# Eight score maxima in a row and a new order of work on every engine of a four-layer transformer kernel

### What does this kernel compute?

```python
ada = silu(c) @ w_ada + b_ada                       # shift, scale, gate, twice
h = layernorm(x) * (1 + scale_a) + shift_a          # layer 0: rmsnorm, also of q and k
q, k, v = split(h @ w_qkv + b_qkv)
attn = softmax(einsum('bhnd,bhmd->bhnm', q, k) * HD ** -0.5)
x = x + gate_a * (einsum('bhnm,bhmd->bhnd', attn, v) @ w_proj + b_proj)
h = layernorm(x) * (1 + scale_f) + shift_f
x = x + gate_f * (gelu(h @ w_fc1 + b_fc1) @ w_fc2 + b_fc2)
# the last layer attends over the 16 heads of one token, not over the 128 tokens
```

### What was edited?

The second sequence's raw scores are drawn in the middle of the MLP of the group before, between the down product of sequence 0 and the up product of sequence 1. VectorE then takes all eight maxima of a group in a row and shifts the first queries at once. The down product of sequence 1 moves behind the first shifted scores. All four weighted products of sequence 0 come ahead of the second shifted scores, `up` is cut in its two pieces, the calls of ScalarE and VectorE are ordered anew, and the `hold` transposes of the last group are gone. No arithmetic operation and no size is changed.

```diff
@@ scalar, in the loop over g @@
-                exponentials(g, 0, (0, 1, 2, 3))
-                exponentials(g, 1, (0,))
+                exponentials(g, 0, (0,))
+                exponentials(g, 0, (1,))
+                exponentials(g, 0, (2,))
+                exponentials(g, 0, (3,))
                 copy_o(g, 0)
                 modulated(N, 0)
+                square_heads(N, 0)
+                exponentials(g, 1, (0,))
                 exponentials(g, 1, (1,))
+                pad_heads(N, 0)
+                values(N, 0)
                 copy_oT(g, 0)
-                exponentials(g, 1, (2, 3))
-                for b in range(GB):
-                    square_heads(N, b)
-                    pad_heads(N, b)
-                    values(N, b)
-                for b in range(GB):
-                    guess_roots(N, b)
+                exponentials(g, 1, (2,))
+                exponentials(g, 1, (3,))
+                pad_heads(N, 1)
+                values(N, 1)
+                guess_roots(N, 0)
+                square_heads(N, 1)
+                guess_roots(N, 1)
+                copy_o(g, 1)
                 if g == 0:
                     bend_gates()
-                copy_o(g, 1)
                 queries(N, 0)
+                mixed_values(N, 0)
                 copy_oT(g, 1)
                 queries(N, 1)
-                mixed_values(N, 0)
                 modulated(g, 1)
                 mixed_values(N, 1)
+                first_use("gelu_table", g, GELU[layer_of(g)])
...
-                first_use("gelu_table", g, GELU[layer_of(g)])
@@ vector @@
             maxima_of(0, 0, (0, 1, 2, 3))
+            maxima_of(0, 1, (0, 1, 2, 3))
+            shift_queries(0, 0)
             for g in range(NG):
                 P, N = g - 1, g + 1
-                shift_queries(g, 0)
+                shift_queries(g, 1)
                 residual(P, 1, 0)
                 statistics(N, 0, 0)
-                maxima_of(g, 1, (0, 1, 2, 3))
+                normalise(N, 0, 0)
                 residual(P, 1, 1)
-                statistics(N, 0, 1)
-                shift_queries(g, 1)
...
-                normalise(N, 0, 0)
+                statistics(N, 0, 1)
                 normalise(N, 0, 1)
+                modulated(N, 0)
                 divide(g, 0)
-                modulated(N, 0)
...
                 maxima_of(N, 0, (0,))
+                maxima_of(N, 0, (1,))
                 normalise(g, 1, 1)
-                maxima_of(N, 0, (1,))
+                maxima_of(N, 0, (2,))
                 modulated(g, 1)
-                maxima_of(N, 0, (2, 3))
+                maxima_of(N, 0, (3,))
+                maxima_of(N, 1, (0,))
+                maxima_of(N, 1, (1,))
+                maxima_of(N, 1, (2,))
+                maxima_of(N, 1, (3,))
+                shift_queries(N, 0)
@@ tensor @@
             scores(0, 0)
...
+            scores(0, 1)
             flip_max(0, 0)
             for g in range(NG):
                 P, N = g - 1, g + 1
-                scores(g, 1)
...
+                flip_max(g, 1)
...
+                shifted_scores(g, 0)
                 down(P, 1)
-                shifted_scores(g, 0)
-                flip_max(g, 1)
-                weighted_values(g, 0, (0, 1))
+                weighted_values(g, 0, (0,))
+                weighted_values(g, 0, (1,))
+                weighted_values(g, 0, (2,))
+                weighted_values(g, 0, (3,))
                 shifted_scores(g, 1)
-                weighted_values(g, 0, (2, 3))
                 flip_rows(N, 0, 0)
                 flip_rows(N, 0, 1)
-                hold(g, 5)
                 o_to_tokens(g, 0)
                 queries_keys_values(N, 0)
-                hold(g, 9)
                 flip_o(g, 0)
                 queries_keys_values(N, 1)
-                hold(g, 7)
+                weighted_values(g, 1, (0,))
                 project(g, 0)
-                weighted_values(g, 1, (0, 1, 2, 3))
+                weighted_values(g, 1, (1,))
+                weighted_values(g, 1, (2,))
+                weighted_values(g, 1, (3,))
                 turn_heads(N, 0)
-                hold(g, 5)
                 o_to_tokens(g, 1)
+                turn_values(N, 0)
                 turn_heads(N, 1)
-                hold(g, 9)
                 flip_o(g, 1)
-                turn_values(N, 0)
-                hold(g, 8)
+                flip_rows(g, 1, 0)
                 project(g, 1)
-                flip_rows(g, 1, 0)
                 scores(N, 0)
...
                 turn_values(N, 1)
...
-                up(g, 0)
+                up(g, 0, 0)
+                up(g, 0, 1)
                 flip_rows(g, 1, 1)
                 down(g, 0)
-                up(g, 1)
+                scores(N, 1)
+                up(g, 1, 0)
                 flip_max(N, 0)
+                up(g, 1, 1)
             down(NG - 1, 1)
```

More of the change, by code:

```diff
@@ L653, in _ @@
                     keep_rows(3, 1)
-                first_use("gelu_table", g, GELU[layer_of(g)])
-                for b in range(GB):
-                    gelus(g, b)
+                gelus(g, 0)
+                gelus(g, 1)
         @block.vector
@@ L894, in _ @@
             maxima_of(0, 0, (0, 1, 2, 3))
+            maxima_of(0, 1, (0, 1, 2, 3))
+            shift_queries(0, 0)
             for g in range(NG):
                 P, N = g - 1, g + 1
-                shift_queries(g, 0)
+                shift_queries(g, 1)
                 residual(P, 1, 0)
                 statistics(N, 0, 0)
-                maxima_of(g, 1, (0, 1, 2, 3))
+                normalise(N, 0, 0)
                 residual(P, 1, 1)
-                statistics(N, 0, 1)
-                shift_queries(g, 1)
                 if N < NG and N % GROUPS == 0:
                     add_ones(layer_of(N))
-                normalise(N, 0, 0)
+                statistics(N, 0, 1)
                 normalise(N, 0, 1)
+                modulated(N, 0)
                 divide(g, 0)
-                modulated(N, 0)
[L910 to L913, removed]
+                head_sums(N, 0)
                 turn(N, 0)
+                head_sums(N, 1)
+                scale_heads(N, 0)
+                scale_heads(N, 1)
+                turn_values(N, 0)
                 residual(g, 0, 0)
@@ L919, in _ @@
                 normalise(g, 1, 0)
-                turn_values(N, 0)
+                turn(N, 1)
                 keys(N, 1)
-                turn(N, 1)
+                turn_values(N, 1)
                 residual(g, 0, 1)
                 statistics(g, 1, 1)
-                turn_values(N, 1)
                 maxima_of(N, 0, (0,))
+                maxima_of(N, 0, (1,))
                 normalise(g, 1, 1)
-                maxima_of(N, 0, (1,))
+                maxima_of(N, 0, (2,))
                 modulated(g, 1)
-                maxima_of(N, 0, (2, 3))
+                maxima_of(N, 0, (3,))
[4 more added lines that the diff above has]
+                shift_queries(N, 0)
             for b in range(GB):
@@ L1122, in project, with up @@
                 eng.matmul(o, oT_rem[:, tok], w_o_rem[l][:, :], start=False, stop=True).then_inc(S["proj_done"], 1)
-            def up(g, b):
+            def up(g, b, piece):
                 l = layer_of(g)
@@ L1128, in up @@
                 tok = slice(b * TOK, (b + 1) * TOK)
[L1129 to L1137, removed]
+                t0, t1 = FC_PIECES[piece]
+                bank = take(f"F{b}{piece}", g)
+                for T in range(t0, t1):
+                    cols = slice(W_F1 + T * 128, W_F1 + T * 128 + FCM[T])
+                    o = bank[0:FCM[T], (T - t0) * TOK:(T - t0 + 1) * TOK]
+                    eng.matmul(o, w_h[l][:, cols], h2T[:, tok], start=True, stop=False)
+                    ins = eng.matmul(o, w_h_rem[l][:, cols], h2T_rem[:, tok], start=False, stop=True)
+                ins.then_inc(S["fc1_done"], 1)
             def down(g, b):
@@ L1171, in _ @@
                 P, N = g - 1, g + 1
-                scores(g, 1)
                 if g == 0:
                     rows_of(2, 0)
+                flip_max(g, 1)
+                if g == 0:
                     rows_of(2, 1)
+                shifted_scores(g, 0)
                 down(P, 1)
-                shifted_scores(g, 0)
-                flip_max(g, 1)
-                weighted_values(g, 0, (0, 1))
+                weighted_values(g, 0, (0,))
+                weighted_values(g, 0, (1,))
+                weighted_values(g, 0, (2,))
+                weighted_values(g, 0, (3,))
                 shifted_scores(g, 1)
-                weighted_values(g, 0, (2, 3))
                 flip_rows(N, 0, 0)
                 flip_rows(N, 0, 1)
-                hold(g, 5)
                 o_to_tokens(g, 0)
                 queries_keys_values(N, 0)
-                hold(g, 9)
                 flip_o(g, 0)
                 queries_keys_values(N, 1)
-                hold(g, 7)
+                weighted_values(g, 1, (0,))
                 project(g, 0)
```

(21 more changed lines are left out.)

### What does the profiler show before the change?

One profiled execution on the slowest core, in us unless ns is written; L12 is line 12 of the kernel. 1 busy time (PEld: TensorE's weight loads), 2 busy tenths in 40 slices (PEclk: granted clock), 3 DMA queues, 4 the chain that ended last, 5 costly groups with the idle time before them and its releaser, 6 DMA issues.

```text
span 309.5 us, 8117 instructions; the slowest of 8 cores (299.1 to 309.5 us)
## 1 busy us (share of the span) xinstructions
PE 268.2 (87%) x2607; PEld 201.1 (65%) x2607; DVE 152.2 (49%) x438; ACT 123.9 (40%) x296; POOL 28.4 (9%) x68
## 2 busy tenths in 40 slices
PE   7789994899898989898989899888689895998985
PEld 7554463538666866686658766776478763887764
DVE  4555727533625573557346624663572735535331
ACT  4152465214245434543454354535324254333441
POOL 5400100140100010001000000000000100000000
PEclk9998997559789998999699869997958879599999
DMA  1642724333300000000000000000000000000000
GB/s 41 195 121 66 208 90 77 131 34 111 75 0 3 2 1 2 2 3 1 2 0 2 2 3 1 2 0 3 2 0 3 1 2 0 2 2 22 1 2 19
DMA packets 15034, 9.57 MB, mean 31 GB/s; under 512 B 8641, under 2 KB 13310, under 8 KB 14994
## 3 DMA queue, kind: packets, MB, share of 16 engines
q1 hardware_dynamic: 13874, 8.75, 10.7%
q10 hardware_dynamic: 1120, 0.30, 0.5%
HBM read 8.69 MB, written 0.35 MB: 29 GB/s over the span
## 4 chain that ended last, share of the span: by engine, by line
PE 61%; issue 13%; DVE 12%; ACT 8%; DMA 3%; DVEq 1%; SPq 1%; ACTq 1%
PE S_bank L1081 10%; PE E_bank L1135 7%; PE E_bank L1136 6%; PE E_bank L1096 5%; PE E_bank L1148 4%; PE E_bank L993 4%; PE E_bank L1021 4%; PE E_bank L1032 4%; PE E_bank L1069 4%; DMA w_h_rem<-in_h_w 3%; PE S_bank L1057 3%; PE E_bank L1022 3%; DVE max_pad L819 3%; ACT gelu L601 2%; ACT probs L568 2%
## 5 line engine op out<-in xcount | busy, mean ns | idle before, releaser
L568 ACT ACTIVATE probs<-S_bank 128x512 f32<-128x512 f32 x64 | 34.5, 598 | 54.7 <-PE S_bank L1081 54.7
L1081 PE MATMUL S_bank<-qT,kT 32*128 32x128 f32 x512 | 38.9, 360 | 7.5 <-DVE max_pad L819 4.7
L1081 PEld LDWEIGHTS S_bank<-qT,kT 32*128 32x128 f32 x512 | 32.4, 253 | 15.8 <-issue 15.3
L402 POOL TENSOR_TENSOR rstd<-var,neg_half 128x1 f32<-128x1 f32 x32 | 17.5, 548 | 265.9 <-DVE var L726 201.3
L819 DVE TENSOR_REDUCE max_pad<-S_bank 128x4 f32<-128x512 f32 x64 | 40.8, 682 | 1.0 <-PE S_bank L1057 0.7
L1135 PE MATMUL E_bank<-h2T,w_h 128*128 128x128 f32 (+1 forms) x160 | 35.1, 304 | 1.3 <-ACT h2T L487 1.1
L1136 PE MATMUL E_bank<-h2T_rem,w_h_rem 128*128 128x128 f32 (+1 forms) x160 | 33.4, 293 | 0.0
L1135 PEld LDWEIGHTS E_bank<-h2T,w_h 128*128 128x128 f32 (+1 forms) x160 | 25.4, 201 | 5.6 <-issue 3.6
L601 ACT ACTIVATE gelu<-E_bank 128x512 f32<-128x512 f32 (+1 forms) x32 | 13.6, 434 | 36.5 <-PE E_bank L1136 36.5
L1136 PEld LDWEIGHTS E_bank<-h2T_rem,w_h_rem 128*128 128x128 f32 (+1 forms) x160 | 26.0, 200 | 0.0
L854 DVE TENSOR_TENSOR gated<-E_bank,gates 128x144 f32<-128x144 f32 x32 | 9.6, 301 | 30.6 <-PE E_bank L1122 26.2
(11 more groups left out here) (125 smaller groups left out, 384.4 us busy)
## 6 DMA issues: line engine op xcount, KB each, us to landing
gates<-gates_dram SPq DMA_DIRECT2D x4, 576.0 KB, 3.8
w_ada<-in_ada SPq DMA_DIRECT2D x3, 432.0 KB
w_f<-in_f_w SPq DMA_DIRECT2D x4, 288.0 KB
w_h<-in_h_w SPq DMA_DIRECT2D x4, 288.0 KB
w_h<-in_h_w SPq DMA_DIRECT2D x4, 216.0 KB
x<-in_x ACTq DMA_DIRECT2D x2, 144.0 KB, 7.2
w_ada<-in_ada SPq DMA_DIRECT2D x1, 288.0 KB
w_o<-in_o_w SPq DMA_DIRECT2D x4, 72.0 KB
```

Source lines behind the costliest of these rows:

```text
L402: eng.tensor_tensor(rstd[i][:, b:b + 1], var[i][:, b:b + 1], neg_half[:, 0:1], ALU.pow)\
L568: eng.activation(probs[b][:, j, :], S_bank[j][:, :], ACT.Exp, scale=float(HD) ** -0.5)\
L1081: ins = eng.matmul(S_bank[j][:, c * TOK:(c + 1) * TOK], unit_rows(kT[b], c, j), unit_rows(qT[b], c, j), start=True, stop=True)
```

### What were the times without the change?

| what | value |
|---|---|
| time, median of 2 runs | 310.18 us (309.48 to 310.89) |
| time of the profiled execution | 311.1 us |
| its span, slowest core (all cores 299.1 to 309.5) | 309.5 us |
| PE busy | 268.2 us, 87% |
| DVE busy | 152.2 us, 49% |
| ACT busy | 123.9 us, 40% |
| granted TensorE clock, mean of the 8 cores' range | 0.873 to 0.914 |
| chain that ended last | PE 61%, issue 13%, DVE 12%, ACT 8% |
| its largest lines | `shifted_scores` L1081 10%, `up` L1135 7% and L1136 6% |

### What did the forecast say?

TensorE's list was taken to bound the kernel, with waits for VectorE at the seam between groups. 310 us less 21 at seven seams, plus 4 lost in the last group, gave 293 us, range 282 to 305.

### Faster or slower?

Change in run time: -9.9%.

The changed kernel takes 278.98 us (277.33 to 280.54, 11 runs) against 309.58 us (307.41 to 310.89, 10 runs): the ratio is 0.901, with a 95% interval of 0.897 to 0.904. The profiled execution took 278.76 us and its slowest core has a span of 277.2 us; the cores lie between 270.2 and 277.2 us, at a granted clock of 0.957 to 0.980.

A forecast was written before the change was run, and what follows sets the result against it.

The forecast's parts named there:

- What bounds the seam: Between two groups TensorE waits for VectorE's late second maxima; first shifted scores take 3.08 us against 1.17, then clock 0.50.
- The new waits: About 1 us a group lost: second raw scores follow first maxima bank by bank; exponentials wait for the table behind gelu.
- About 3 us a group, at seven seams 21 us: Gain at each seam between groups from earlier, faster shifted scores, less new waiting: about 3 us, at seven seams 21.
- the forecast's 1.9 by waiting and 1.2 by the clock: Per seam: first shifted scores gain 1.9 us by pace; second shifted scores gain 1.2 us if the clock holds.
- About 4 us lost: Last group: without 43 dummy transposes, part of the last 25 us runs at 1.2 GHz, about 4 us lost.
- The waits only move: Strongest rival: TensorE blocks at second raw scores, clock falls there; seams give nothing, last group loses 6 us; 316 us.

### Why was the prediction right in its direction and wrong in its size?

**The main cause.** TensorE stopped waiting where one group hands over to the next (the seam), and its clock stopped falling behind those waits. About half of the gain lies in two groups out of eight, the two in which the last layer, which attends over the heads of one token, is prepared (the token groups): 16.6 of 35.0 us on the core that was slowest before, 16.7 of 29.4 in the mean of all cores. The gain needs both halves of the new order: the second sequence's maxima taken under the up product, and a seam on TensorE and VectorE in which both shifts of queries are done back to back ahead of the products that use them. With the first half alone the kernel took 298.65 us; with VectorE's second maxima put back late in the changed kernel 319.47 us; with the seam's old order of calls put back 304.80 us; with both halves 278.98. The wait and the half clock are seen together when the seam order is put back: TensorE waits 2.11 us for the second shift, and from the last part of this wait on the clock stands at 0.50 for 6.8 us. In the changed kernel the two shifts are 1.2 us apart in every group, TensorE waits for neither, and the clock is 1.00 over both token groups on seven of the eight cores.

**What bounds the seam: right.** The prediction said that VectorE takes the second maxima too late, that the first shifted scores are paced by them, and that the clock falls behind this. After the change they take 1.52 us where they took 3.08, the second ones 1.51 where they took 2.42, and ScalarE's wait for both fell from 54.7 to 3.9 us in all. Two readings were a little off. The 1.17 us that the first ones were measured against is the time of the raw scores, not of the same product, and they did not come down to 1.2. And the clock did not fall behind every seam: core 0 of the kernel before passed two of its four attention groups (those of the first three layers, after the first group) at 1.00, at 30.4 and 30.5 us each.

**The new waits: smaller than allowed for.** 1 us a group was set aside. The second raw scores take 1.43 us instead of 1.17. The exponentials did not wait for the table: in the seam read on core 7 it was loaded and used by 133.98 us, the first shifted scores ended at 134.14, and the exponentials started at 134.29.

**"About 3 us a group, at seven seams 21 us": the step that failed.** It read one attention group on the slowest core and multiplied. The four groups of that kind after the first gained 12.7 us on that core, 3.2 each, which is the term as forecast (10.6 us, or 2.7 each, in the mean of all cores). The two groups in which the token layer is prepared gained 16.6 us, 8.3 each, where 6 us was counted for both. They took 37.5 us each on core 0 against 30.4 and 30.5 for the attention groups before them, at a clock of 0.77 against 1.00. They held a second wait, which the change reaches with calls that the prediction did not price (ScalarE's copies, `mixed_values`, the values' transposes; some of VectorE's lie behind the dots of the diff). In the timeline of the kernel before, on core 0:

```profile
213.41 0.71 DVE L801 STREAM_TRANSPOSE qT<-qk_mix 128x512 f32<-128x512 f32 x1 [3.04 <-ACT qk_mix L523]
...
217.36 0.45 PE L1111 MATMUL E_bank<-ident,o_tok 128*128 128x128 f32 x1 [2.04 <-DVE o_tok L838]
```

and windows there, up to this wait and behind it:

```profile
213.00:217.20 4.20, 1.61 (x36) 1.01 (x34) 3.02 (x9) 1.43 (x7) 0.55 (x1) 1.00 0.02 4
217.20:227.40 10.20, 9.29 (x64) 8.24 (x64) 5.64 (x13) 3.55 (x10) 0.55 (x1) 0.50 0.00 1
```

ScalarE copied the next queries only behind all exponentials; VectorE's list stood 3.04 us for them, its division of the attention output came late, TensorE waited 2.04 us, and the next 10.2 us, with most of the first up product, ran at 1.2 GHz. In the kernel after, on core 2, the same two places read:

```profile
199.09 0.71 DVE L807 STREAM_TRANSPOSE qT<-qk_mix 128x512 f32<-128x512 f32 x1 [0.96 <-ACT qk_mix L523]
...
203.27 0.63 PE L1054 MATMUL E_bank<-ident,vT 128*128 128x128 f32 x4
...
204.53 0.30 PE L1123 MATMUL E_bank<-ident,o_tok 128*128 128x128 f32 x1 [0.63 <-DVE o_tok L844]
```

Two parts of the diff do this, and each taken back alone costs about as much: with ScalarE's list of before, 286.58 us, the two groups 61.3 us instead of 56.8 on core 3; with the token layer's calls in their old order, 284.40 us and 61.5. With the seam's order put back they took 68.1 us, though that run makes a wait of its own (VectorE's second shift behind a normalisation that waits for GpSimd). The three losses, 4.5, 4.7 and 11.3 us, add up to more than the 16.6 us gained, so they overlap, or hold the wait that the last of these runs made itself, and how the gain divides between the seam and the second wait stays open.

**How much is clock and how much is waiting: partly open.** The kernel before gives one measure by itself. Its core 6 passed the first token group with a shorter fall of the clock than core 0, with the same instructions; windows of core 6:

```profile
196.60:230.00 33.40, 27.07 (x304) 20.90 (x304) 18.55 (x50) 13.85 (x37) 2.19 (x4) 0.95 0.01 2
```

33.4 us at 0.95 against 37.5 us at 0.77: 4.1 us of a token group are clock. The changed kernel shows the same within one run: seven cores need 28.2 us for this group, and core 0, on which the clock falls for 6.8 us in it, 31.1. From 37.5 to 28.2 are 9.3 us; by an estimate from these rows about 4 to 5 of them are clock and the rest is waiting that went away. In the attention groups, 30.4 us at a clock of 1.00 became 28.6 us, 1.8 us by waiting alone. The slowest core gained 3.2 us there, so about 1.4 by the clock, close to the forecast's 1.9 by waiting and 1.2 by the clock. The page "TensorE: Matmul & The Clock Gate" of the Trainium skill (section "Terms") reckons the loss as the time at the reduced rate times the share of the rate that is missing. By that estimate core 0 lost 8.6 us of its 37.5 and core 6 lost 1.7 of its 33.4, a difference of 6.9 us, where the rows show 4.1. So here the rule gives more than was measured, probably as part of the slow stretch was waiting anyway. The attempt to keep the clock up in the kernel before with 18 dummy transposes a group took 315.12 us: the cores' clock rose from between 0.873 and 0.914 to between 0.934 and 0.970, but the transposes paced the scores at 1.0 us a bank, where a maximum takes 0.62, which by an estimate from the rows ate what the clock gave. So no run shows what the clock alone is worth in the whole kernel.

**"About 4 us lost" without the dummy transposes: wrong.** With all 43 put back into the changed kernel it took 278.96 us, against 278.98. The clock does fall in the last group without them, late and for 3.4 to 10.2 us, and this costs up to 1.7 us on some cores and nothing that the kernel's times show. With this term at zero and the token groups at their 16.6 us instead of 6, the forecast's sum is 310 - 21 - 10.6 = 278 us, against 278.98 measured. That this comes so close is partly luck: the first and the last group and the start, which have one seam of 3 us in the sum, gave 5.7 us on the core that was slowest before and 2.2 in the mean of all cores, and the slowest core after is another one.

**"The waits only move": did not happen on TensorE.** The second raw scores take 0.3 us longer than before, and between the first group and the last the clock falls on three cores only, once each, for 3.4 to 6.8 us. ScalarE's wait did move in part: ahead of the gelus it stands idle 51.3 us instead of 36.5, and this held nothing up.

### What carries over to other kernels?

Price a new order by each kind of group that it passes through, and read the clock of each: the groups in which it stands at 0.77 can hold more of the gain than those in which the wait was found. When one engine's result is moved earlier, move what waits for it in the other lists too: half of such a change can be slower than none, as 319.47 us against 309.58 shows. An engine's list that stops for one late input delays all that stands behind it, so put calls whose input comes late behind those on which another engine waits.

### What did the runs show of the hardware that was not expected?

- The clock fell after short waits: a single wait of 2.04 us, in a stretch of 4.2 us in which TensorE was busy for 1.61, was followed by 10.2 us at 1.2 GHz.
- Cores that run the same program in one launch lose the clock at different groups: the first token group of the kernel before took 33.4 us on core 6 and 37.5 us on core 0. The metric is the slowest core, so part of the gain is that the cores drew together: 299.1 to 309.5 us before, 270.2 to 277.2 us after, while the mean of the cores fell from 303.3 to 273.9 us.
- Dummy transposes put between waits are not free even where the engine would have been idle: four of them and one score product took 1.0 us, where the maximum that the product waits for comes every 0.62 us.
